# A two-layer gated cross-attention block: context halves made once, kept in DRAM and loaded by the second layer, and half-precision key and value products in the first

## The chip, the cores and the metric

One core of a Trainium2 chip runs the whole program. The metric is the device time of one execution in microseconds (us). The engines are named as the profile names them: PE (TensorE, matrix products and transposes), DVE (VectorE), ACT (ScalarE), POOL (GpSimd) and SP (SyncE, which here only issues transfers).

## The reference

The input is x, 8 sequences of 100 tokens by 128 features, and a context of 8 by 1444 rows by 128 features. Two layers run one after the other. Cut to the parts that matter here:

```python
# layer 0: self attention (16 heads of 8), then cross attention over the context
k = einsum('btd,hde->bhte', ctx, Wk2)          # 1444 keys per sequence, 16 heads x 8
v = einsum('btd,hde->bhte', ctx, Wv2)
scores = einsum('bhse,bhte->bhst', q, k) * 8 ** -0.5
o = einsum('bhst,bhte->bhse', softmax(scores), v)
# then a feed-forward block, one dense expert, layer norms, gates
# layer 1: cross attention over the same context, 16 heads of 64, with a mask
q, k, v = x @ Wq, ctx @ Wk, ctx @ Wv
y = softmax(q k^T * scale + mask) v @ Wo
# then a router with the 2 best of 8 experts
```

Both layers read the same context. The outputs are 32-bit.

## The kernel before, in words

The program is a chain of phases: setup, self attention, the first cross attention (`cross_attention_0_phase`), two dense phases (`feed_forward_phase` for "ffn" and "expert0"), the second cross attention (`cross_attention_1_phase`) and the experts. Each phase is one block in which every engine has its own instruction stream, and the streams are ordered by semaphores.

**Halves.** A 32-bit value is split into a 16-bit "high" part (a rounded copy) and a 16-bit "low" part (the value less its high part). A product of two such values is made as three 16-bit products: high by high, high by low and low by high.

**First cross attention.** It works a batch (one sequence) at a time, 8 of them, in `STEPS` = 24 steps. A step makes the scores of one of 12 context tiles (120 or 121 rows) for half of the heads (L823), ACT takes the exponential (L899), and two steps later PE multiplies by the values (L806). Between these, PE, ACT and DVE do 50 "side jobs" for the next batch, in the order of `JOBS0`, spread over the steps: 4 `tr` jobs turn the context (three transposes each, L765) and ACT copies them out as 32-bit `x0_contextT` (L865); 3 `k` jobs make keys from it in 32-bit products (L771), of which ACT keeps the high part (L861) and DVE the low one (L936); 4 `v` jobs make values (L775, ACT copies out at L876); 39 `n` jobs make provisional scores (L784) of which DVE takes the maximum (L942); the `m` job turns the negated maxima (L788), DVE copies them (L950), and SP moves them as one small row transfer (L659, `shift_rows`) into the queries `x0_queries`. The scores of the next batch begin with a wait for that transfer. The side jobs use three PSUM banks in turn ("lanes"); a bank is free again when its last reader is done.

SP issues, in this order for each batch: twelve transfers of keys (L651), two of context (L595, L597), the store of one expert's halves (L670), two loads of the next expert (L662, L664), and then waits for the maxima and issues the row (L659). POOL builds the masked queries (L698, L706) and splits one expert a batch into halves (L731, L733).

**Second cross attention.** Again 8 batches of 24 steps, 12 for each half of the heads ("unit"). A step has 8 score products (L1353, L1356), an exponential (L1420), a high part (L1426, ACT), a low part (L1506, DVE), 6 value products (L1320) and a running sum on POOL (L1265). Side jobs: `q` (queries, L1277), `n` (provisional scores L1291, maxima L1476), `m`, `sum` (16 small products, L1301), and, at steps 10 and 11 of each batch (`TURN_STEPS1`), 4 `tr` jobs that turn the next batch's context (L1285), after which ACT and DVE make the high and low part of the turned context (L1392, L1465) and of the context as loaded (`split_values`, L1380 and L1450). Two side banks are used in turn. For the first batch all of these run ahead of the first step.

## Time and profile before

| | |
|---|---|
| time, median of 3 runs | 1322.36 us (1320.95 to 1324.96) |
| time of the profiled execution | 1321.42 us |
| its span in the profile | 1319.3 us |
| busy share PE, DVE, ACT, POOL | 87%, 71%, 53%, 36% |
| mean granted clock of PE | 0.934 of full |
| first cross attention | about 102 to 432 us of the span |
| second cross attention | about 532 to 1184 us of the span |

Busy time counts how long an engine had an instruction in it. Matrix products overlap, so a PE that is busy all the time is not PE at its peak. The granted clock is 1.00 at 2.4 GHz and 0.50 at 1.2 GHz.

### The profile page before, as it was taken

What the parts mean: (1) busy time and instruction counts of PE and PEld (TensorE: products, weight loads), DVE (VectorE), ACT (ScalarE), POOL (GpSimd) and SP (SyncE); (2) the same over time, 40 slices, a digit from 0 to 9 for tenths busy, and PEclk for the clock granted to TensorE, in tenths of its full rate; (3) what the DMA queues carried; (4) which work ended last, traced back from release to release, by engine and by line L of the source; (5) the groups of instructions that cost most, each with busy time, mean ns of one, the idle gap of its engine ahead of it and who ended that gap; (6) DMA issues with size and microseconds to landing.
All of it is one profiled execution on the core that took longest, in us unless ns stands there. A gap on an engine that the chain in (4) does not pass through costs nothing. (4 is left out here: it accounts for less than half of the span.)

```text
span 1319.3 us, 24260 instructions
## 1 busy us (share of the span) xinstructions
PE 1141.8 (87%) x9378; PEld 762.4 (58%) x9378; DVE 931.1 (71%) x2072; ACT 695.7 (53%) x914; POOL 480.9 (36%) x306
## 2 busy tenths in 40 slices
PE   2858799999999544799999999999999999988597
PEld 1543555565555333466666766666666666668354
DVE  5856556677553455688778878877778777849666
ACT  1232566666667212266565755666656566650385
POOL 6107222211220100055556555565555556560000
PEclk9987799999999777699999999999999999989699
DMA  6003312233220220100101001010100000002040
GB/s 119 3 2 92 79 48 68 77 90 90 67 67 19 53 49 17 26 2 1 27 2 28 1 3 26 1 28 1 28 1 1 1 1 1 1 1 65 15 150 13
DMA packets 68039, 45.00 MB, mean 34 GB/s; under 512 B 28020, under 2 KB 61260, under 8 KB 67796
## 3 DMA queue, kind: packets, MB, share of 16 engines
q1 hardware_dynamic: 66316, 42.84, 13.0%
q8 instruction: 74, 1.21, 0.4%
q10 hardware_dynamic: 1608, 0.62, 0.2%
q14 instruction: 41, 0.34, 0.1%
HBM read 29.25 MB, written 4.63 MB: 26 GB/s over the span
## 5 line engine op out<-in xcount | busy, mean ns | idle before, releaser
L1265 POOL TENSOR_TENSOR x_sums<-x_sums,x_probs 120x800 f32<-120x800 f32 (+1 forms) x176 | 334.2, 1899 | 237.5 <-DVE x_probs_low L1506 236.8
L1420 ACT ACTIVATE x_probs<-psum,x_boost 120x800 f32<-120x800 f32 (+1 forms) x192 | 178.0, 927 | 237.8 <-PE psum L1356 237.7
L1476 DVE CUSTOM_DVE_ANT_0 x_junk<-psum,x_masked 100x480 f16<-100x480 f32 (+1 forms) x384 | 248.9, 657 | 55.8 <-PE psum L1291 45.4
L1506 DVE TENSOR_TENSOR x_probs_low<-x_probs,x_probs_high 120x800 f16<-120x800 f32 (+1 forms) x192 | 218.5, 1138 | 26.1 <-ACT x_probs_high L1426 22.8
L899 ACT ACTIVATE x_probs<-psum 120x800 f32<-120x800 f32 (+1 forms) x192 | 156.8, 837 | 101.5 <-PE psum L823 94.9
L942 DVE TENSOR_REDUCE x_max<-psum 128x1 f32<-128x480 f32 (+1 forms) x312 | 178.8, 649 | 27.9 <-PE psum L784 26.3
L1426 ACT ACTIVATE x_probs_high<-x_probs 120x800 f16<-120x800 f32 (+1 forms) x192 | 167.1, 870 | 6.2
L1291 PE MATMUL psum<-x_context_high,x_queries_high 128*100 128x480 f16 (+1 forms) x384 | 146.0, 384 | 12.6 <-DVE x_max L1476 11.9
L1320 PE MATMUL psum<-x_probs_high,x_values_high 120*128 120x400 f16 (+1 forms) x384 | 129.0, 336 | 1.6 <-DVE x_probs_low L1506 1.6
L1320 PE MATMUL psum<-x_probs_high,x_values_low 120*128 120x400 f16 (+1 forms) x384 | 127.9, 333 | 0.0
L1320 PE MATMUL psum<-x_probs_low,x_values_high 120*128 120x400 f16 (+1 forms) x384 | 127.8, 333 | 0.0
L784 PE MATMUL psum<-x_keys_high,x_queries_blocks 128*128 128x480 f16 (+1 forms) x312 | 109.2, 383 | 5.9 <-DVEq L939 3.5
L823 PE MATMUL psum<-x_queries,x_keys 97*120 97x400 f16 (+1 forms) x384 | 97.1, 340 | 7.3 <-DMA x_queries<-x_shift 7.3
L1353 PE MATMUL psum<-x_queries_high,x_context_high 128*120 128x400 f16 (+1 forms) x384 | 98.1, 337 | 2.1 <-DMA x_select<-x_shift 2.1
L1356 PE MATMUL psum<-x_select,x_masked 101*120 101x400 f16 (+1 forms) x384 | 98.9, 339 | 0.0
L1353 PE MATMUL psum<-x_queries_high,x_context_low 128*120 128x400 f16 (+1 forms) x384 | 98.2, 338 | 0.0
L1353 PE MATMUL psum<-x_queries_low,x_context_high 128*120 128x400 f16 (+1 forms) x384 | 97.8, 337 | 0.0
L706 POOL TENSOR_TENSOR x_queries<-x_queries_rows,group_mask 96x400 f16<-96x400 f16 x32 | 26.3, 852 | 181.2 <-PE psum L823 180.3
L168 PE MATMUL psum<-identity,normalised 100*128 100x100 f32 x48 | 9.5, 380 | 95.6 <-DVEq L1128 31.7
L806 PE MATMUL psum<-x_probs,x_values 120*32 120x100 f32 (+1 forms) x3072 | 85.8, 252 | 0.1
L1291 PEld LDWEIGHTS psum<-x_context_high,x_queries_high 128*100 128x100 f16 x384 | 48.1, 126 | 54.5 <-DVE x_max L1476 28.0
L806 PEld LDWEIGHTS psum<-x_probs,x_values 120*32 120x32 f32 (+1 forms) x3072 | 64.6, 109 | 22.9 <-issue 11.6
(224 smaller groups left out, 1721.5 us busy)
## 6 DMA issues: line engine op xcount, KB each, us to landing
context<-in_ctx SPq DMA_DIRECT2D x16, 480.0 KB
x_keys<-x_keys_high SPq DMA_DIRECT2D x64, 90.2 KB, 2.1
x_expert<-in_L_ffn_w SPq DMA_DIRECT2D x16, 256.0 KB, 5.8
expert_parts<-x_expert_halves SPq DMA_DIRECT2D x8, 512.0 KB, 6.7
expert_weights<-expert_parts SPq DMA_DIRECT2D x8, 512.0 KB, 5.5
context<-in_ctx SPq DMA_DIRECT2D x16, 242.0 KB
x_keys<-x_keys_low SPq DMA_DIRECT2D x32, 90.2 KB, 2.2
router_weight_rows<-router_rows SPq DMA_DIRECT2D x1, 2400.0 KB, 12.2
```

The source lines that it names most:

```text
L784: ins = nc.tensor.matmul(bank[:, 0:w], qbd[:, u, 128 * a:128 * a + 128], khigh[:, u, o:o + w], start=True, stop=True)
L806: ins = nc.tensor.matmul(ps[32 * g:32 * g + 32, ACC, j * S:(j + 1) * S], values[0:ROWS[t], u, t, G * j + g:G * j + g + 2, :].rearrange("p ...
L899: nc.scalar.activation(probs[0:ROWS[t], s % RING, :, :], ps[0:ROWS[t], 2 * half:2 * half + 2, 0:G * S], ACT.Exp, scale=SCALE0).then_inc(se ...
L942: nc.vector.tensor_reduce(mx[:, a, c:c + 1], bank[:, 0:w], AX_X, ALU.max).then_inc(free, 1)
L1265: ins = pool.tensor_tensor(dst, dst, src, ALU.add)
L1291: ins = nc.tensor.matmul(bank[0:S, 0:w], qhigh[:, unit, a * S:(a + 1) * S], chigh[:, u, o:o + w], start=True, stop=True)
L1320: ins = nc.tensor.matmul(ps[:, ACC + c, 0:HALF], left[0:ROWS[t], u, t, :], right[0:ROWS[t], v % HALF_RING, c * HALF:(c + 1) * HALF], start ...
L1353: nc.tensor.matmul(ps[0:r, 2 * (s % 2) + c, 0:HALF], left[:, u, o:o + r], right[:, unit, HALF * c:HALF * (c + 1)], start=(k == 0), stop=False)
L1420: nc.scalar.activation(halves(probs[0:r, s % RING, :], HALF), ps[0:r, 2 * (s % 2):2 * (s % 2) + 2, 0:HALF], ACT.Exp, bias=boost[0:r, 0:1], ...
L1426: nc.scalar.activation(phigh[0:r, s % HALF_RING, :], probs[0:r, s % RING, :], ACT.Copy).then_inc(sem("x1_probs_high_ready"), 1)
L1476: nc.vector.tensor_tensor_reduce(junk[:, scratch, 0:w], bank[0:S, 0:w], masked[0:S, u, o:o + w], 1.0, -3.0e38, ALU.add, ALU.max, mx[:, a, ...
L1506: nc.vector.tensor_tensor(plow[0:r, s % HALF_RING, :], probs[0:r, s % RING, :], phigh[0:r, s % HALF_RING, :], ALU.subtract).then_inc(sem(" ...
```

## The change

In the first cross attention the turned context is kept as a high and a low half (`chigh`, `clow`) instead of one 32-bit copy. The `k` and `v` jobs become three 16-bit products, with halves of the two weights that POOL makes during self attention. POOL also splits each context tile as loaded (`split_tiles`). SP stores all four halves in DRAM (`turned_parts`, `tile_parts`). In the second cross attention the `tr` jobs and the splits of the context are gone; SP loads the four halves (`load_parts`), for the first two batches in the "ffn" phase. Loads of the mask become a part of their own.

```diff
-TURN_STEPS1 = (10, 10, 11, 11)
-TURNS1 = [("tr", q, 0) for q in range(TT // TG)]
...
+    core.vparts = core.ctx[:, :, :, :].rearrange("p u t d -> p (u t d)").bitcast(F16).rearrange(
+        "p (r u t d) -> p r u t d", r=2, u=2, t=TT)
+    core.w2_parts = {n: sb(f"parts_{n}", [D, 2, 128], F16) for n in ("Wk2", "Wv2")}
...
+                pool.wait_ge(sem("cross_weights_loaded"), 48)
+                for n, parts in core.w2_parts.items():
+                    raw = core.wraw[n][:, :, :].rearrange("d h e -> d (h e)")
+                    link(nc.gpsimd.tensor_copy(parts[:, 0, :], raw))
+                    link(nc.gpsimd.tensor_tensor(parts[:, 1, :], raw, parts[:, 0, :], ALU.subtract))
...
+def move_tiles(eng, part, tiles, moved, store):
+    part = part.rearrange("p (t d) -> p t d", d=D)
+    for span in (slice(0, TALL), slice(TALL, TT)):
+        r = ROWS[span.start]
+        here, there = tiles[0:r, span, :], part[0:r, span, :]
+        eng.dma_start(there if store else here, here if store else there).then_inc(moved, 16)
...
@@ first cross attention, SP @@
                 def load_context(b, u):
+                    sp.wait_ge(sem("x0_tiles_split"), b - 1)
                     load_context_tiles(core, sp, b, u, sem(f"x0_context_loaded{u}"))
+                def store_turned(n):
+                    sp.wait_ge(sem("x0_contextT_ready"), TT // TG * (n + 1))
+                    for r, half in enumerate((chigh, clow)):
+                        sp.dma_start(core.turned_parts[n, r, :, :], half).then_inc(sem("x0_turned_stored"), 16)
+                def store_tiles(n):
+                    sp.wait_ge(sem("x0_tiles_split"), n + 1)
+                    for r in range(2):
+                        move_tiles(sp, core.tile_parts[n, r, :, :], tile_halves[:, r, :, :], sem("x0_tiles_stored"), True)
...
                 stack_keys(0, 0)
+                store_turned(0)
+                shift_rows(0, 0)
                 load_context(2, 0)
-                shift_rows(0, 0)
...
+                store_tiles(0)
+                for n in range(1, NB):
                     stack_keys(n, n % 2)
+                    store_turned(n)
+                    if n < NB - 2:
+                        load_context(n + 2, n % 2)
+                    store_tiles(n)
                     store_expert(n - 1)
                     load_expert(n)
                     shift_rows(n, n % 2)
...
@@ POOL @@
+                def split_tiles(n, u):
+                    pool.wait_ge(sem(f"x0_context_loaded{u}"), 16 * (n - u) + 32)
+                    if n:
+                        pool.wait_ge(sem("x0_tiles_stored"), 64 * n)
+                    high, low = tile_halves[:, 0, :, :], tile_halves[:, 1, :, :]
+                    for tiles in (slice(0, TALL), slice(TALL, TT)):
+                        r = ROWS[tiles.start]
+                        link(pool.tensor_copy(high[0:r, tiles, :], ctx[0:r, u, tiles, :]))
+                    for tiles in (slice(0, TALL), slice(TALL, TT)):
+                        r = ROWS[tiles.start]
+                        link(pool.tensor_tensor(low[0:r, tiles, :], ctx[0:r, u, tiles, :], high[0:r, tiles, :],
+                                                ALU.subtract))
+                    pool.sem_inc(sem("x0_tiles_split"), 1)
...
                     stacks(n, n % 2)
+                    split_tiles(n, n % 2)
                     split_expert(n - 1)
...
@@ PE, k and v jobs @@
-                        ins = nc.tensor.matmul(bank[:, 0:w], core.wraw["Wk2"][:, :, :].rearrange("d h e -> d (h e)"),
-                                               ctxT[:, o:o + w], start=True, stop=True)
+                        wk = core.w2_parts["Wk2"]
+                        for r, (left, right) in enumerate(((0, chigh), (1, chigh), (0, clow))):
+                            ins = nc.tensor.matmul(bank[:, 0:w], wk[:, left, :], right[:, o:o + w],
+                                                   start=(r == 0), stop=(r == 2))
...
+                            for r, (left, right) in enumerate(((chigh, 0), (chigh, 1), (clow, 0))):
+                                ins = nc.tensor.matmul(bank[0:ROWS[t], D * (t % TG):D * (t % TG + 1)],
+                                                       left[:, OFF[t]:OFF[t] + ROWS[t]], wv[:, right, :],
+                                                       start=(r == 0), stop=(r == 2), skip_group_check=True)
...
@@ ACT, tr job @@
-                        nc.scalar.activation(ctxT[:, o:o + w], bank[:, 0:w], ACT.Copy
-                                             ).then_inc(sem("x0_contextT_ready"), 1)
-                        act.wait_ge(sem("x0_contextT_ready"), TT // TG * n + a + 1)
-                        act.sem_inc(free, 1)
+                        if a == 0 and n:
+                            act.wait_ge(sem("x0_turned_stored"), 32 * n)
+                        nc.scalar.activation(chigh[:, o:o + w], bank[:, 0:w], ACT.Copy
+                                             ).then_inc(sem("x0_turned_high"), 1)
...
@@ DVE, tr job @@
+                    if kind == "tr":
+                        if a == 0 and n:
+                            dve.wait_ge(sem("x0_turned_stored"), 32 * n)
+                        dve.wait_ge(sem("x0_turned_high"), TT // TG * n + a + 1)
+                        o, w = OFF[TG * a], sum(ROWS[TG * a:TG * a + TG])
+                        nc.vector.tensor_tensor(clow[:, o:o + w], bank[:, 0:w], chigh[:, o:o + w], ALU.subtract
+                                                ).then_inc(sem("x0_contextT_ready"), 1)
+                        dve.wait_ge(sem("x0_contextT_ready"), TT // TG * n + a + 1)
+                        dve.sem_inc(free, 1)
...
@@ ffn phase and second cross attention, SP @@
+def load_parts(core, eng, b):
+    u, loaded = b % 2, core.sem(f"x1_parts_loaded{b % 2}")
+    for r, turned in enumerate((core.chigh, core.clow)):
+        eng.dma_start(turned[:, u, :], core.turned_parts[b, r, :, :]).then_inc(loaded, 16)
+        move_tiles(eng, core.tile_parts[b, r, :, :], core.vparts[:, r, u, :, :], loaded, False)
...
+                for b in range(NB):
+                    if b >= 1 and b + 1 < NB:
+                        load(b + 1)
+                    if b + 2 < NB:
+                        sp.wait_ge(sem("x1_mask_ready"), b + 1)
+                        load_mask(core, sp, b + 2)
+                    shift_rows(b, 1)
+                    if b + 1 < NB:
+                        shift_rows(b + 1, 0)
```

The last `load(b + 1)` waits for the value products of batch b - 1 and then calls `load_parts`. In the second cross attention the first `n` job of a batch waits for `x1_parts_loaded`, and both `split_values` functions, the `tr` branches of PE, ACT and DVE, and the wait of the first value product for the split are removed.

## Rows read from the trace of the kernel before

**Rows 1.** Busy time by stretch: one batch of the first attention, one half batch of the second.

```profile
255.00:294.00 39.00, 35.94 (x515) 22.11 (x516) 24.81 (x44) 25.04 (x38) 9.71 (x8) 1.00 0.30 76
668.36:709.01 40.65, 39.75 (x244) 27.63 (x243) 33.35 (x72) 26.85 (x35) 21.77 (x13) 1.00 0.00 1
```

**Rows 2.** Timeline of one batch, first attention: start, us, engine, line, count, [idle before].

```profile
255.33 0.55 PE L823 MATMUL psum<-x_queries,x_keys 97*121 97x400 f16 x2 [0.68 <-DMA x_queries<-x_shift]
...
259.21 0.47 ACT L865 ACTIVATE x_contextT<-psum 128x360 f32<-128x360 f32 x1
259.82 1.05 PE L771 MATMUL psum<-x_contextT,raw_Wk 128*128 128x484 f32 x2 [1.25 <-ACT x_contextT L865]
...
260.90 0.57 ACT L861 ACTIVATE x_keys_high<-psum 128x484 f16<-128x484 f32 x1 [1.23 <-PE psum L771]
...
261.62 0.66 DVE L936 TENSOR_TENSOR x_keys_low<-psum,x_keys_high 128x484 f16<-128x484 f32 x1 [8.29 <-ACT x_keys_high L861]
...
266.14 1.57 PE L775 MATMUL psum<-raw_Wv,x_contextT 128*121 128x128 f32 x12
...
270.97 20.05 DVE L942 TENSOR_REDUCE x_max<-psum 128x1 f32<-128x484 f32 x35 [3.74 <-PE psum L784]
...
300.21 0.66 DVE L936 TENSOR_TENSOR x_keys_low<-psum,x_keys_high 128x484 f16<-128x484 f32 x1 [8.29 <-ACT x_keys_high L861]
```

**Rows 3.** Fastest 16-bit products with a weight load each, in self attention.

```profile
46.27 0.35 PE L409 MATMUL psum<-self_keys,self_query_blocks 128*100 128x100 f16 x4
```

**Rows 4.** Low part of turned context on DVE, second attention: count, busy, mean ns.

```profile
L1465 DVE TENSOR_TENSOR x_context_low<-psum,x_context_high 128x363 f16<-128x363 f32 x8 | 4.3, 539 | 15.3 <-ACT x_context_high L1392 10.7 <-PE psum L1285 4.6
```

**Rows 5.** POOL and SP in the same batch of the first attention.

```profile
257.32 1.04 POOL L731 CAST x_expert_halves<-x_expert 128x1024 f16<-128x1024 f32 x1
258.44 2.12 POOL L733 TENSOR_TENSOR x_expert_halves<-x_expert,x_expert_halves 128x1024 f16<-128x1024 f32 x1
...
264.74 0.55 SPq L651 DMA_DIRECT2D x_keys<-x_keys_high  x1
...
291.95 0.84 SPq L659 DMA_DIRECT2D x_queries<-x_shift  x1
```

**Rows 6.** Transfers in that batch; the last two columns are DMA share and GB/s.

```profile
276.00:280.00 4.00, 3.99 (x48) 1.91 (x45) 4.00 (x8) 2.55 (x4) 0.00 (x0) 1.00 1.05 275
...
284.00:288.00 4.00, 3.99 (x48) 2.09 (x47) 4.00 (x8) 2.36 (x3) 0.00 (x0) 1.00 0.00 0
```

**Rows 7.** PE at steps 22, 2, (sums), 3, 10, 22, second attention.

```profile
628.82 0.50 PE L1353 MATMUL psum<-x_queries_high,x_context_high 128*120 128x400 f16 x2
...
640.74 0.50 PE L1353 MATMUL psum<-x_queries_high,x_context_high 128*121 128x400 f16 x2
...
644.93 1.57 PE L1301 MATMUL psum<-x_ones,x_sums 121*100 121x1 f32 x16 [0.18 <-DVE x_max L1476]
646.37 0.53 PE L1353 MATMUL psum<-x_queries_high,x_context_high 128*121 128x400 f16 x2
...
666.91 0.50 PE L1353 MATMUL psum<-x_queries_high,x_context_high 128*120 128x400 f16 x2
...
706.55 0.50 PE L1353 MATMUL psum<-x_queries_high,x_context_high 128*120 128x400 f16 x2
```

**Rows 8.** DVE and POOL in step 2 and 3 of the same batch.

```profile
641.67 2.05 DVE L1506 TENSOR_TENSOR x_probs_low<-x_probs,x_probs_high 121x800 f16<-121x800 f32 x1
...
645.53 1.00 DVE L1506 TENSOR_TENSOR x_probs_low<-x_probs,x_probs_high 121x800 f16<-121x800 f32 x1
...
641.49 1.40 POOL L1246 TENSOR_SCALAR x_masked<-x_mask_raw 100x1444 f16<-100x1444 uint8 x1
```

**Rows 9.** PE ahead of the first step of the second attention.

```profile
531.94 2.64 PE L1285 MATMUL psum<-identity,context 121*128 121x121 f32 x12 [1.44 <-PEq L1039]
...
537.40 1.40 PE L1291 MATMUL psum<-x_context_high,x_queries_high 128*100 128x484 f16 x6 [0.69 <-ACT x_queries_high L1392]
```

**Rows 10.** The same half of an earlier batch; the third column from the end is the granted clock.

```profile
588.95:631.28 42.33, 41.43 (x245) 28.40 (x244) 33.35 (x72) 26.84 (x35) 21.77 (x13) 0.96 0.00 1
```

More of the change, by code:

```diff
@@ L692, in _ @@
             def _(pool):
+                link = chain(core, pool, "pool_steps")
                 for u in range(2):
@@ L1052, in _ @@
                 for b in range(2):
-                    load_layer1_batch(core, sp, b, b)
+                    load_mask(core, sp, b)
+                sp.wait_ge(sem("x0_turned_stored"), 32 * NB)
+                sp.wait_ge(sem("x0_tiles_stored"), 64 * NB)
+                for b in range(2):
+                    load_parts(core, sp, b)
             else:
@@ L1142, in side_order_1 @@
             order.append((s, *JOBS1[k], s // TT, 1 - s // TT))
-        if s < TT:
-            order += [(s, *TURNS1[k], 1, 0) for k, at in enumerate(TURN_STEPS1) if at == s]
     assert len(order) % SIDES1 == 0
@@ L1191, in cross_attention_1_phase @@
         first_order, full_order = side_order_1(True, False), side_order_1(False, False)
[L1192 to L1193 removed]
+        early_splits = count(early_jobs, ("q",))
+        batch_splits = sum(o[1] == "q" for o in full_order)
         unit_splits = count(JOBS1, ("q",))
@@ L1225, in _ @@
                 shift_rows(0, 0)
-                def batch(b, u):
-                    load(b + 2, u)
-                    shift_rows(b, 1)
-                    shift_rows(b + 1, 0)
-                for b in range(NB - 2):
-                    batch(b, b % 2)
-                shift_rows(NB - 2, 1)
-                shift_rows(NB - 1, 0)
-                shift_rows(NB - 1, 1)
+                for b in range(NB):
[4 more added lines that the diff above has]
+                        load_mask(core, sp, b + 2)
+                    shift_rows(b, 1)
+                    if b + 1 < NB:
+                        shift_rows(b + 1, 0)
             @block.gpsimd
@@ L1860, in program @@
         core.ones = core.sb("x1_ones", [128, 1])
+        core.chigh, core.clow = (core.sb(f"context_turned_{n}", [D, 2, T], F16) for n in ("high", "low"))
         core.boost = core.sb("x1_boost", [128, 1])
```

129 lines of the change are left out of this document (42 added, 87 removed).

## The prediction

> **What bounds the kernel now.** I read the time by stage first. The change touches the two cross attentions, which are 330 and 652 us of the span of 1319. The phases between them are chains of small DVE steps, and nothing in them is changed but which transfers SP issues.
>
> In the first attention the stage table shows PE busy for 35.9 of 39 us and DVE for 24.8 [rows 1]. That looks like a PE bound, so I read the timeline of one batch. It repeats to 0.01 us: the first low part of the keys starts at 261.62 and at 300.21, a period of 38.59 us [rows 2]. DVE's stream explains the whole period. It sits idle 8.29 us, until the first keys come. It then makes three low parts and four maxima, idles 3.74 us while PE makes values, and takes 35 maxima back to back in 20.05 us. It ends with the negated maxima and the row that SP sends. In those 20 us DVE is the bound and PE has slack. In the two idle stretches it is a chain over PE and ACT. So a faster PE helps here only if it shortens the 8.29 or the 3.74. The next batch's first scores wait for the row (PE idle 0.68), which closes the loop.
>
> In the second attention I took the start of each step's first score product. From step 22 of one batch to step 10 of the next, 12 steps without context turns, it is 666.91 - 628.82 = 38.09 us. The next 12 steps, with the turns, take 706.55 - 666.91 = 39.64 us [rows 7]. PE is busy 39.75 of 40.65 us in a stretch of that half [rows 1]. This stage is bound by PE.
>
> **First attention, part by part.** The clock is at full speed in every row used here.
>
> *The low part of the turned context* is new on DVE, four a batch. The same operation in the second attention takes 0.54 us [rows 4]. DVE is idle in these 8.29 us, so its load costs nothing, but it stands in the chain: the `k` jobs waited for ACT's fourth copy (259.21 + 0.47, PE starts at 259.82, [rows 2]) and now wait for the low part behind it. Also the fourth `tr` job starts later, since its bank is freed by DVE and not by ACT; that stays under ACT's exponential, which runs before the fourth copy. I add 0.54 and 0.06 for the hand-over: 0.6 us.
>
> *Key products.* A 32-bit product shows as two records, 1.05 us for the first chunk with its latency [rows 2]. The 16-bit ones start every (0.35 - 0.21) / 3 = 0.047 us for 100 columns with a new weight load each, 0.21 being the length of one [rows 3]; that is 0.00047 us a column, 0.68 us for three times 484. The chunk took 0.88 us to the next instruction, so the first high part comes 0.2 to 0.25 earlier. Chain so far: +0.35 us. The second and third keys are held by ACT's other work and follow the first.
>
> *Value products.* Twelve records take 1.57 us, 0.13 each [rows 2]. There are 24, so 3.1 us, all of it ahead of the 35 maxima. In their place come 36 products of 128 columns, 36 x 0.060 = 2.2 us. That shortens the 3.74 by 0.9 us, provided ACT's copies keep up; each is 0.5 us.
>
> Sum: 0.35 - 0.9, about -0.5 us a batch, and seven batches have side jobs: **-3.5 us**. If the low part is fully hidden it is -1.1 a batch, -8. If ACT eats the value saving it is +0.6, +4. The first batch's own jobs run ahead of the loop; there the same chain costs +0.4 once, and PE works far ahead of DVE, so nothing comes back.
>
> *POOL's splits.* 1024 columns cost 1.04 and 2.12 us [rows 5], so 1536 cost 1.6 + 3.2 = 4.8 us a batch. POOL is busy 9.7 of 39 us [rows 1]. The expert's split moves from 257.3 to about 262.5 and ends near 265.5; SP first wants it after the key transfers, at about 273. The masked queries behind it are wanted a batch later. Cost nothing; without that cover every us beyond 8 would be one. The four small weight splits in self attention sit where POOL waits for DVE; nothing.
>
> *Stores.* Six more issues a batch at about 0.6 us each (as at 264.74, [rows 5]) put SP's last big issue near 281 instead of 277. The row is issued at 291.95, so 10 us of cover are left. Bytes: four halves of 128 x 1444 x 2 bytes, 1.48 MB, at the 275 GB/s of the busiest stretch is 5.4 us, and the transfers are idle from 284 to 288 [rows 6]. Cost nothing. The new waits (ACT and DVE for the store of the previous turned halves, SP for the split tiles) are satisfied a good part of a batch early: the turned store goes out near 274 and is wanted at 294. Behind SP's wait stand the expert transfers and the row.
>
> **Second attention.** *Ahead of the first step* the 12 transposes go; they run at half clock, 2.64 us with latency [rows 9]. The queries move up by 2.4 us, but PE will by then have worked 2.4 us less, so I let more of them run at half clock. The chain of provisional scores, which starts at 537.40, then starts about **1.7 us** earlier. Bounds 1 and 2.4. The value splits of that batch lay under the wait for the row: nothing.
>
> *In the loop*, seven turn halves. What goes: 12 transposes of 0.1 us on PE (half of 2.64 / 12, [rows 9]), four copies and 1.6 us of splits on ACT, four low parts and 1.9 us of splits on DVE. The two halves do the same otherwise, except that POOL's mask of the next batch falls into the half without turns. First term: 39.64 - 38.09 = 1.55 us. Second: in the half without turns, steps 2 to 3 take 646.37 - 640.74 = 5.63 us, against about 4.35 that PE's own work there comes to, an estimate: 14 products of 0.17 (0.50 for two less 0.33 of latency for one), three wider ones of 0.2 and the small sums, 1.4 (1.57 less latency, [rows 7]). DVE is what is late there: its low part takes 2.05 us while the mask runs on POOL, and 1.00 a step later [rows 8]. Freed of turns, the other half has neither that nor the splits in front of it, so I take half of the 1.28, 0.65 us. Together 2.2 us, times seven: **-15.4 us**. Bounds: PE's 1.25 alone, -9; the whole stall gone, 2.8 each, -20.
>
> *Clock.* The same half takes 42.33 us at a mean clock of 0.96 in one batch and 40.65 at 1.00 in another [rows 1, 10]: a dip to 1.2 GHz costs 1.7 us. Cutting the loop into stretches of 3 us, I count five such dips, rows 10 holding the first; four lie in turn halves, right after the step with the small sums, where PE idles for DVE. With less idling I expect about three left, **-3.4 us**; from none lost to all, 0 to -8.5.
>
> *Loads.* 1.48 MB a batch at 5.4 us, issued after step 2 and wanted at step 12, some 30 us later: nothing. In "ffn" they replace loads of the 32-bit context, again long before use.
>
> **Sum.** -3.5 + 0.4 - 1.7 - 15.4 - 3.4 = -23.6. From the profiled execution's 1321.4 this gives 1297.8; that execution is 0.9 below the median of 1322.4. I say **1298 us**.
>
> **Rivals.**
> 1. *Slower: the row behind the stores.* The row of maxima shares the queue with 1.48 MB of new stores. If those are still moving at 292, the row lands later by up to 5.4 us in each of seven batches, +38: 1298 + 38 = 1336. It decides from 23.6 / 7 = 3.4 us a batch. For it: the loop already waits 0.68 us for the row, and the transfers run at share 1.05 from 276 to 280. Against: 10 us between SP's last big issue and the row, and idle transfers from 284. Chance 6%. The Trainium skill, DMA: Bandwidth & Descriptors, "Queues, rings and completion order", says that one issuer's transfers share a ring on each transfer engine and are consumed in ring order; by that rule queued stores would hold the row, and no row here shows whether they do.
> 2. *Small gain.* Only PE's own transposes are saved (-9), the low part costs the full 0.6 a batch (+4), the dips stay: 1321.4 - 9 - 1.7 + 4.4 = 1315. For it: steps are held by several engines at once. Chance 13%.
> 3. *POOL holds DVE.* The splits on POOL fall at 257 to 262, just where DVE makes the new low parts and the first keys. DVE's low part in the second attention doubled beside a POOL operation [rows 8]. If the same happens here, up to 2.1 us, POOL's longest [rows 5], is added in seven batches: 1298 + 15 = 1313. Against: the first low part of the keys takes 0.66 in a batch where POOL works beside it. Chance 3%. The Trainium skill, SBUF — State Buffer, "SBUF: two separate sides", gives DVE and POOL an exclusive port pair, which a DVE operation wants when both its inputs are in SBUF; the new low parts read PSUM, so by that rule this rival is empty, and the trace agrees as far as the 0.66 goes.
> 4. *Larger gain.* Stall and dips all go, 1321.4 - 20 - 8.5 - 1.7 - 4 = 1287. Chance 7%.
> 5. *No change*: the turn halves are paced by something that stays. Then 1320. Against it stands the difference of 1.55 us between the halves. Chance 3%.
>
> **How the numbers follow.** The forecast has 68%. Its own range is 1290 to 1306. The range for 8 in 10, 1286 to 1313, takes in rival 4, and most of rivals 2 and 3; it leaves out rivals 1 and 5 and the edges. About 0.3% is what a measurement of this kernel tells from no change; by that, faster is 68 + 13 + 3 + 7 = 91%, same 3%, slower 6%.
>
> **What would show it.** In the new trace: the period of the first attention near 38.1 us, with DVE's idle stretches near 8.6 and 3.0 instead of 8.29 and 3.74; steps 10 to 22 of the second attention at 37.3 to 37.6 us in batches without a dip; the first step of it at 1.7 us less from the phase's start; PE idle before the row still below 1 us. I am wrong if that last idle grows (rival 1), if steps 10 to 22 stay above 38.4 (rival 2), or if low parts in the first attention take over 1 us (rival 3). The clock dips are the term I can least place.

## The result, and the profile after

| | before | changed |
|---|---|---|
| time, median | 1322.72 us (1320.95 to 1324.96, 4 runs) | 1299.22 us (1296.43 to 1302.71, 4 runs) |
| profiled execution, its span | 1321.42, 1319.3 us | 1296.43, 1294.7 us |
| busy share PE, DVE, ACT, POOL | 87%, 71%, 53%, 36% | 86%, 72%, 52%, 40% |

The ratio is 0.982, with a 95% interval of 0.9804 to 0.9837. Forecast were 1298 us and a range of 1286 to 1313. Five more runs of the same kernel gave 1295.45 to 1297.49. With both lots the median of nine is 1297.0.

The total is right, but its terms are not all right. Here is the span of both profiled executions, cut at the same events. "The row" is the small transfer of maxima, and its cast is DVE's last operation before it (`x_shift`); a period runs from one cast to the next. A "dip" is a stretch of the second attention's loop in which PE's granted clock fell to 1.2 GHz.

| stretch | forecast | profiled |
|---|---|---|
| first attention's own jobs, to its first row of maxima | +0.4 | +1.1 |
| its seven periods | -3.5 | -0.9 |
| from the last of them to the second attention's phase | 0 | -0.8 |
| ahead of the second attention's first step | -1.7 | -1.1 |
| seven turn halves, apart from dips | -15.4 | -16.7 |
| clock dips in the loop, five before and one now | -3.4 | -6.8 |
| rest of the loop, and the experts | 0 | +0.6 |
| sum | -23.6 | -24.6 |

*Second attention.* The starts of PE's first score product at steps 22, 2, 3, 10, 14, 15 and 22 of the changed kernel, to be read beside [rows 7]:

```profile
623.58 0.50 PE L1414 MATMUL psum<-x_queries_high,context_turned_high 128*120 128x400 f16 x2
...
635.50 0.50 PE L1414 MATMUL psum<-x_queries_high,context_turned_high 128*121 128x400 f16 x2
...
641.13 0.53 PE L1414 MATMUL psum<-x_queries_high,context_turned_high 128*121 128x400 f16 x2
...
661.67 0.50 PE L1414 MATMUL psum<-x_queries_high,context_turned_high 128*120 128x400 f16 x2
...
673.60 0.50 PE L1414 MATMUL psum<-x_queries_high,context_turned_high 128*121 128x400 f16 x2
...
678.38 0.53 PE L1414 MATMUL psum<-x_queries_high,context_turned_high 128*121 128x400 f16 x2
...
698.92 0.50 PE L1414 MATMUL psum<-x_queries_high,context_turned_high 128*120 128x400 f16 x2
```

The half without turns still takes 38.09 us. The turn half takes 37.25, where it took 39.64. Its step with the small sums (the "sums step", 14 to 15) takes 678.38 - 673.60 = 4.78 us; before, in the same batch, it took 5.89 (rows in the section on DVE's splits). The sums step of the other half (2 to 3) keeps its 5.63 us.

*Stages.* One batch of the first attention, the two halves above, and the one dip left in the loop; the columns are those of [rows 1], the clock third from the end:

```profile
252.99:291.41 38.42, 34.69 (x530) 21.10 (x531) 26.95 (x49) 24.63 (x38) 14.25 (x11) 1.00 0.40 116
623.58:661.67 38.09, 37.24 (x226) 25.93 (x225) 30.98 (x65) 23.25 (x29) 22.89 (x14) 1.00 0.15 43
661.67:698.92 37.25, 37.05 (x226) 25.94 (x225) 30.07 (x65) 23.26 (x29) 21.55 (x13) 1.00 0.01 1
942.00:945.00 3.00, 3.00 (x23) 2.44 (x23) 1.38 (x4) 0.00 (x0) 2.08 (x2) 0.84 0.68 191
945.00:948.00 3.00, 3.00 (x11) 1.55 (x10) 1.34 (x4) 1.80 (x2) 0.12 (x1) 0.59 0.07 23
```

*First attention.* The timeline of one batch, as [rows 2] of before:

```profile
255.24 0.55 PE L872 MATMUL psum<-x_queries,x_keys 97*121 97x400 f16 x2 [0.65 <-DMA x_queries<-x_shift]
...
258.39 0.47 ACT L916 ACTIVATE context_turned_high<-psum 128x360 f16<-128x360 f32 x1
...
257.17 0.54 DVE L985 TENSOR_TENSOR context_turned_low<-psum,context_turned_high 128x363 f16<-128x363 f32 x1 [3.90 <-ACT context_turned_high L916]
258.31 0.53 DVE L985 TENSOR_TENSOR context_turned_low<-psum,context_turned_high 128x361 f16<-128x361 f32 x1 [0.60 <-ACT context_turned_high L916]
...
259.82 0.53 DVE L985 TENSOR_TENSOR context_turned_low<-psum,context_turned_high 128x360 f16<-128x360 f32 x1 [0.22 <-DVE context_turned_low L985]
...
260.50 0.57 PE L819 MATMUL psum<-context_turned_high,parts_Wk 128*128 128x484 f16 x2 [1.32 <-DVE context_turned_low L985]
...
262.02 0.66 DVE L994 TENSOR_TENSOR x_keys_low<-psum,x_keys_high 128x484 f16<-128x484 f32 x1 [1.67 <-ACT x_keys_high L910]
...
270.72 20.05 DVE L1000 TENSOR_REDUCE x_max<-psum 128x1 f32<-128x484 f32 x35 [3.10 <-PE psum L833]
```

The last low part begins 0.96 us after ACT's last copy is done, because the last three stand in a row on DVE, 0.76 us apart. The first keys' low part starts 262.02 - 252.99 = 9.03 us after the row's cast in this batch, 8.67 in the batch before it, and 261.62 - 253.05 = 8.57 in the kernel before. DVE's idle time ahead of the 35 maxima is 3.10 us, not 3.74. So the period is 38.42 or 38.05 us in turn, where it was 38.60. Two differ: the first one, 39.95 (40.36 before), and the one from 291.41 on, 39.80. In that one the row is late: the first scores start 3.75 us after the cast instead of 2.25, and PE's clock is at 0.50 from 295.5 to 298.9 us.

### The profile page after: what moved, and what is told of

Its sections match the earlier page's. It is cut to its first block and busy times, and to the rows that moved or that the text cites. A ratio compares the mean times of both kernels' runs of the same rounds, so it can differ in the third digit from the quotient of the medians.

```text
span 1294.7 us, 24337 instructions
## 1 busy us (share of the span) xinstructions
PE 1115.7 (86%) x9402; PEld 745.2 (58%) x9402; DVE 926.0 (72%) x2056; ACT 672.1 (52%) x866; POOL 521.9 (40%) x342
## 3 DMA queue, kind: packets, MB, share of 16 engines
q8 instruction: 74, 1.21, 0.4%
## 5 line engine op out<-in xcount | busy, mean ns | idle before, releaser
L1541 DVE TENSOR_TENSOR x_probs_low<-x_probs,x_probs_high 120x800 f16<-120x800 f32 (+1 forms) x192 | 224.6, 1170 | 35.9 <-ACT x_probs_high L1476 33.7
L1381 PE MATMUL psum<-x_probs_high,context 120*128 120x400 f16 (+1 forms) x768 | 246.1, 333 | 1.6 <-DVE x_probs_low L1541 1.6
L1354 PE MATMUL psum<-context_turned_high,x_queries_high 128*100 128x480 f16 (+1 forms) x384 | 144.2, 382 | 7.5 <-DVE x_max L1512 6.6
L1381 PE MATMUL psum<-x_probs_low,context 120*128 120x400 f16 (+1 forms) x384 | 127.4, 332 | 0.0
L1381 PEld LDWEIGHTS psum<-x_probs_high,context 120*128 120x128 f16 (+1 forms) x768 | 74.8, 97 | 48.8 <-DVE x_probs_low L1541 2.4
L1414 PE MATMUL psum<-x_queries_high,context_turned_high 128*120 128x400 f16 (+1 forms) x384 | 97.7, 336 | 2.1 <-DMA x_select<-x_shift 2.1
L1414 PE MATMUL psum<-x_queries_high,context_turned_low 128*120 128x400 f16 (+1 forms) x384 | 96.8, 334 | 0.0
L1414 PE MATMUL psum<-x_queries_low,context_turned_high 128*120 128x400 f16 (+1 forms) x384 | 96.6, 333 | 0.0
L1354 PEld LDWEIGHTS psum<-context_turned_high,x_queries_high 128*100 128x100 f16 x384 | 48.2, 126 | 42.4 <-DVE x_max L1512 17.4
```

Source lines behind the costliest of these rows:

```text
L1354: ins = nc.tensor.matmul(bank[0:S, 0:w], qhigh[:, unit, a * S:(a + 1) * S], chigh[:, u, o:o + w], start=True, stop=True)
L1381: ins = nc.tensor.matmul(ps[:, ACC + c, 0:HALF], left[0:ROWS[t], u, t, :], right[0:ROWS[t], v % HALF_RING, c * HALF:(c + 1) * HALF], start ...
L1414: nc.tensor.matmul(ps[0:r, 2 * (s % 2) + c, 0:HALF], left[:, u, o:o + r], right[:, unit, HALF * c:HALF * (c + 1)], start=(k == 0), stop=False)
L1541: nc.vector.tensor_tensor(plow[0:r, s % HALF_RING, :], probs[0:r, s % RING, :], phigh[0:r, s % HALF_RING, :], ALU.subtract).then_inc(sem(" ...
```

## The experiments

"Halves" are 12 steps of the second attention from step 10 (turn half) or from step 22. Dips are counted in pieces of 3 us. A row is "late" where the scores that wait for it start 0.5 us or more later after the cast than in other batches. All ratios are to the kernel before.

### The first attention's part alone

```diff
+    core.w2_parts = {n: sb(f"parts_{n}", [D, 2, 128], F16) for n in ("Wk2", "Wv2")}
-        ctxT = sb("x0_contextT", [D, T])
+        chigh_t, clow_t = (sb(f"x0_context_turned_{n}", [D, T], F16) for n in ("high", "low"))
...
```

> The kernel before with the first attention's part of the change alone: turned context kept as halves, key and value products in 16 bits, the two weight splits on POOL. No stores, no splits of the tiles as loaded, and the second attention as before. My theory after reading the trace of the changed kernel: the first attention gives nothing that a measurement can tell. Its start-up chain costs about 1.1 us, four of seven periods lose 0.5 and three 0.2, and there is no late row since nothing new is on the queue. So 1322.7 + 1.1 - 2.5 = about 1321 us, ratio 0.999, between 1319 and 1324. The recorded prediction's sum for this part was -3.1, so 1319.6. Rival: the stores and POOL's splits were what held the first attention in the changed kernel; without them the period falls to about 38.1 in every batch or lower and the whole to 1317 or less.

Measured: 1326.43 us, ratio 1.0036 (1.0023 to 1.0049). It is slower, which neither side had. Its trace is 6.9 us longer than that of the kernel before. Half of this, 3.5 us, lies in the loop of the second attention, where the code is the same but the clock dips seven times and not five; it says nothing of the first attention. Of the rest, 2.7 us are there at the first row's cast, at 138.11 us, 0.3 come up to the last one and 0.4 ahead of that loop. Two rows came late. Behind the first period (39.67), those without a late row are 38.41 and 38.04, as in the changed kernel, though nothing is stored here and POOL splits no tiles. The start shows why the own jobs cost more than the forecast 0.4 us. First the kernel before, then this one, PE between the turns and the keys:

```profile
108.00 2.66 PE L771 MATMUL psum<-x_contextT,raw_Wk 128*128 128x484 f32 x6 [1.54 <-ACT x_contextT L865]
```

```profile
109.65 0.97 PE L780 MATMUL psum<-x_context_turned_high,parts_Wk 128*128 128x484 f16 x2 [3.18 <-DVE x_context_turned_low L942]
...
110.41 0.61 PE L780 MATMUL psum<-x_context_turned_low,parts_Wk 128*128 128x484 f16 x1
```

PE waits for the low parts, 3.18 us instead of 1.54. Behind that wait its clock is at 0.50, so a product of 484 columns takes 0.40 us and not 0.20. In the trace of the changed kernel the keys start at the same 109.66, but the transposes before them end 1.1 us later, so PE idles 2.10, and it is at 1.00 from 108 us on; there the own jobs cost 1.1. Which of the two happens is not fixed by this kernel: the run with the values spread, further down, has the changed kernel's code up to here, and its trace shows a wait of 3.22 us and 0.50 behind it.

### No stores

```diff
-                    store_turned(n)
-                    store_tiles(n)
...
-                    split_tiles(n, n % 2)
```

> The changed kernel, but only batch 0's halves are stored and only its tiles are split on POOL; the second attention loads batch 0's halves for every batch, so this leaves out seven of eight stores and splits (its output is that of another context). My theory: stores and splits cost what shows in one late row, some 1.4 us, and otherwise nothing. So 1299.2 - 1.5 = about 1298 us, with every period of the first attention at 38.4 or less and no row later than the others. Rival (the row behind the stores, one queue): they cost more than 3 us in all, the time falls to 1295 or less, and the idle time ahead of each batch's first scores is shorter in all batches.

Measured: 1297.28 us (1296.28 to 1298.07), beside 1297.0 for the nine runs of the changed kernel. Seven eighths of the stores and of POOL's splits cost nothing that shows. A late row is still there, which the expectation ruled out, at 332.06 us, where nothing is stored:

```profile
332.06 0.55 PE L868 MATMUL psum<-x_queries,x_keys 97*121 97x400 f16 x2 [1.76 <-DMA x_queries<-x_shift]
```

### PE's transposes alone put back

```diff
+                    elif kind == "tr":
+                        for t in range(TG * a, TG * a + TG):
+                            ins = nc.tensor.transpose(bank[:, o:o + ROWS[t]], core.ident[0:ROWS[t], :], ...)
```

> The changed kernel with twelve 32-bit transposes put back on PE at steps 10 and 11 of each batch but the last of the second attention, of the identity and into the side banks; nothing reads them, ACT and DVE get no work of theirs. It tells what of the 2.39 us saved in each turn half was PE's. By the recorded prediction's first bound PE's share is 1.25 us: halves of 38.5 instead of 37.25, so 1299.2 + 7 x 1.25 = 1308 us, and one or two clock dips more would add 1.7 each. Rival: DVE and ACT held the step, PE's transposes fill its idle time, the halves stay at 37.3 to 37.5 and the time at 1299 to 1301. Second rival: PE's part is the whole, then the halves are at 39.6 and the time at 1316.

Measured: 1311.91 us, ratio 0.9925 (0.9912 to 0.9938). The turn halves are 38.46 us: PE's share of the 2.39 is 1.21, as the first bound had it. But 7 x 1.21 = 8.5 us is not the 14.9 measured over 1297.0. The rest is dips: five in the loop against one, four more at 1.7 us, 6.8. All five come at the sums step of the half without turns. Steps 14 to 15 stay at the changed kernel's length:

```profile
675.99 0.50 PE L1423 MATMUL psum<-x_queries_high,context_turned_high 128*121 128x400 f16 x2
...
680.78 0.53 PE L1423 MATMUL psum<-x_queries_high,context_turned_high 128*121 128x400 f16 x2
```

### DVE's splits left out, then ACT's too

```diff
                 def split_values(n, u):
                     dve.wait_ge(sem("x1_values_high_ready"), n + 1)
+                    if n > 1:
+                        dve.sem_inc(sem("x1_values_split"), 1)
+                        return
```

> The kernel before, without DVE's low parts of the context tiles in batches 2 to 7 of the second attention (it leaves these out; the value products use those of batches 0 and 1). PE's and ACT's work stays. With only PE's transposes put back the turn halves took 38.46 against 37.25 without them and 39.64 before, so 1.18 us of the 2.39 is ACT's and DVE's. Theory, the recorded prediction's: DVE's splits stand in front of its low parts of the probabilities and these are late at step 14; then six turn halves fall by about 1.1 to 38.5, 1322.5 - 7 = about 1316 us. Rival: ACT's copies are late, or DVE's four low parts of the turned context; then the halves stay at 39.5 or more and the time above 1320.

> As the last, and without ACT's copies of the context tiles in batches 2 to 7 too (both splits are left out). If DVE's splits are the cause, this adds nothing: within 1 us of the run before, about 1316 us, halves at 38.5. If ACT's 1.6 us of copies are, the halves fall here and not there, to 38.5 and 1315 us. If both stay at 39.6, it is the turned halves' own work on the two engines.

Measured: 1319.92 us (0.9961, 0.9942 to 0.9979), and 1315.23 us (0.9922, 0.9893 to 0.995). The turn halves are 38.79 and 38.46 us. Steps 14 and 15 of the same batch: the kernel before, without DVE's splits, and without both:

```profile
680.12 0.50 PE L1353 MATMUL psum<-x_queries_high,x_context_high 128*121 128x400 f16 x2
...
686.01 0.53 PE L1353 MATMUL psum<-x_queries_high,x_context_high 128*121 128x400 f16 x2
```

```profile
680.51 0.50 PE L1353 MATMUL psum<-x_queries_high,x_context_high 128*121 128x400 f16 x2
...
685.64 0.66 PE L1353 MATMUL psum<-x_queries_high,x_context_high 128*121 128x400 f16 x2
```

```profile
680.58 0.50 PE L1353 MATMUL psum<-x_queries_high,x_context_high 128*121 128x400 f16 x2
...
685.36 0.53 PE L1353 MATMUL psum<-x_queries_high,x_context_high 128*121 128x400 f16 x2
```

That is 5.89, 5.13 and 4.78 us. Of the second term DVE's splits are about 0.8 us and ACT's copies 0.35. The copies and low parts of the turned context cost nothing there. The first run stays above the 1316 that was expected, and gains less than 6 x 0.85, since it has seven dips, two more than before. The second has five, one of them twice as long: the half with it takes 41.79 us.

### Half-precision products in place of the transposes

```diff
-                            ins = nc.tensor.transpose(...)
+                        for _ in range(1 if a == 3 else 2):
+                            ins = nc.tensor.matmul(bank[:, 0:HALF], core.ident16[:, :], qhigh[:, 0, 0:HALF], ...)
```

> The changed kernel with seven 16-bit products of 400 columns at steps 10 and 11 of the second attention in place of the twelve 32-bit transposes of the run that put only PE's transposes back; nothing reads them. They take 7 x 0.17 = 1.2 us, as the transposes did. That run had five stretches of the loop at half clock, against one in the changed kernel, and so had both runs of the kernel before without its splits; so PE's work in steps 10 and 11 brings the dips, not its idling for DVE. Theory: it is the amount of work, so the dips come back: halves of 38.45 and 39.8, 1311 us as in that run. Rival: it is the transposes in 32 bits themselves; then one or two dips, halves of 38.45 and 38.1, about 1305 us.

Measured: 1312.43 us, ratio 0.9927 (0.9913 to 0.9941). The turn halves are 38.40 us and there are five dips again, all in halves without turns, which then take 39.8 to 39.9 instead of 38.1 to 38.3. So it is not the 32-bit transposes themselves. Nor does it take PE's idling at step 14: in this run, in the one with PE's transposes alone and in the one without either split that step is short, and there are five dips all the same. But the other sums step, 2 to 3, still idles in all three. Here are the two sums steps of one batch, first before, then with PE's transposes alone (length, then PE's busy time):

```profile
640.74:646.37 5.63, 4.79 (x35) 3.33 (x33) 5.55 (x12) 3.18 (x5) 4.02 (x3) 1.00 0.01 3
680.12:686.01 5.89, 4.99 (x35) 3.29 (x33) 5.82 (x13) 3.11 (x5) 3.06 (x3) 1.00 0.02 3
```

```profile
637.89:643.51 5.62, 4.78 (x34) 3.35 (x33) 4.72 (x9) 1.98 (x3) 3.77 (x3) 1.00 0.90 258
675.99:680.78 4.79, 4.59 (x35) 3.34 (x33) 4.68 (x12) 3.18 (x5) 2.67 (x2) 1.00 0.01 3
```

PE idles 0.84 and 0.90 us in the first pair, 0.84 and 0.20 in the second. The 14 traces hold 40 dips in this loop. All begin in or right behind a sums step, 39 of them one in which PE idled 0.84 us or more, one (without DVE's splits) one with 0.34, and none one with 0.20. Before, four of five stand at step 14 or 15. With that step short, in the three runs, they stand at step 2 or 3, apart from one in a batch whose splits were left in. What these runs share is 1.2 us more work of PE in steps 10 and 11. It also shifts the time at which every later sums step comes. Whether the work or the shift brings the dips, and whether they would stay with the idling of step 2 gone as well, no run tells.

### The value jobs spread

```diff
-         + [("n", h, c) for c in range(1) for h in range(4)] + [("v", q, 0) for q in range(TT // TG)]
-         + [("n", h, c) for c in range(NC) for h in range(QB) if c or h >= 4] + [("m", 0, 0)])
+         + amid([("n", h, c) for c in range(NC) for h in range(QB)], [("v", q, 0) for q in range(TT // TG)])
+         + [("m", 0, 0)])
```

> The changed kernel with the four value jobs of the first attention spread among the provisional scores, one behind each eighth score from the seventh, instead of standing together ahead of the 35 maxima. Nothing is left out. In the changed kernel DVE idles 3.1 us there while PE makes values. If that idle time is on the path as the prediction has it (DVE's stream sets the period), spreading them takes most of it away: the period falls from 38.3 to about 35.5, and 7 x 2.8 = 20 us go: 1280 us. Rival: PE or ACT's exponentials set the batch and DVE's idle time moves to another place: period at 37.5 or more, 1294 us or more.

Measured: 1300.84 us, ratio 0.9852 (0.9835 to 0.9869). The rival holds. DVE's idle 3.10 us is gone as one piece and comes back in small ones: in all, DVE idles 3.23 us among the 39 maxima, against 3.30 in the changed kernel. The undisturbed periods are 38.34 and 38.7 us:

```profile
216.55:254.89 38.34, 34.80 (x530) 21.02 (x531) 27.32 (x49) 24.52 (x38) 14.24 (x11) 1.00 0.42 116
```

```profile
233.31 4.64 DVE L1011 TENSOR_REDUCE x_max<-psum 128x1 f32<-128x484 f32 x8 [0.79 <-PE psum L844]
238.54 2.35 DVE L1011 TENSOR_REDUCE x_max<-psum 128x1 f32<-128x480 f32 x4 [0.60 <-PE psum L844]
```

DVE now waits for PE. PE has 34.8 us of work in 38.3 and is the bound, apart from its own idle time at the start of the batch: in the changed kernel 0.65 for the row, 0.76 for a side bank, 0.95 to 1.32 for the low parts, 0.84 for a bank again.

### The turns ahead of the row, and the first keys early

```diff
                             if s == 0:
+                                for k in [] if last else range(TURNED_AHEAD):
+                                    job(k, b + 1, 1 - u)
                                 pe.wait_ge(sem("x0_shift_loaded"), 16 * (b + 1))
```

> The changed kernel with the first three turning jobs of the first attention moved ahead of the wait for the row, on PE and on ACT. Nothing is left out. Theory after the run with spread values: PE is the bound of that stage, 34.7 of 38.05 us, and what is left is its idle time at the batch's start: 0.65 for the row, 0.76 for a side bank, 0.95 for the low parts, 0.84 for a bank again. Moving the turns fills the first and takes most of the second and third: period 36.4 to 36.9 instead of 38.05 to 38.42, seven times 1.6, 1299.2 - 11 = about 1288 us. Rival: DVE is the bound (its block of 35 maxima, 20.05 us, stays, and its wait of 3.1): then the period stays above 37.8 and the time above 1296.

Measured: 1286.76 us, ratio 0.9713 (0.9684 to 0.9742), periods of 36.84 and 36.95 us. The first low part of the keys starts 7.55 or 7.43 us after the cast instead of 9.03 or 8.67, and that is the whole gain of 1.48 or 1.22 us. Behind it DVE's stream is as it was, 3.10 us idle and then 35 maxima.

```diff
-JOBS0 = ([("tr", q, 0) for q in range(TT // TG)] + [("k", c, 0) for c in range(NC)]
+JOBS0 = ([("tr", q, 0) for q in range(3)] + [("k", 0, 0), ("tr", 3, 0)] + [("k", c, 0) for c in range(1, NC)]
...
-                        if a == 0:
-                            pe.wait_ge(sem("x0_contextT_ready"), TT // TG * (n + 1))
+                        pe.wait_ge(sem("x0_contextT_ready"), TT // TG * n + a + 2)
```

> As the run with the turns ahead, and the first key job is put ahead of the fourth turning job and waits for the low parts of its own columns alone (two of four), the second for three. Nothing is left out. Theory: the chain from turns to keys is shorter by one low part and its hand-over at least, 0.75 us, so period 35.8 to 36.2 and about 1284 us; the first batch's own jobs, which cost 1.1 to 2.4 us in the changed kernel, get most of that back. Rival: ACT's exponentials between the copies set the keys, and nothing comes on top of the run with the turns ahead: within 2 us of it.

Measured: 1280.13 us, ratio 0.9661 (0.9634 to 0.9687), periods of 36.24 and 36.61 us. PE in one batch start of it, where no row is late: the wait for the row is gone, and 0.79 us for the low parts is the longest left.

```profile
210.80 1.15 PE L812 MATMUL psum<-identity,context 121*128 121x121 f32 x9
211.78 0.84 PE L874 MATMUL psum<-x_queries,x_keys 97*121 97x400 f16 x4
213.42 0.57 PE L819 MATMUL psum<-context_turned_high,parts_Wk 128*128 128x484 f16 x2 [0.79 <-DVE context_turned_low L991]
...
216.77 0.56 PE L819 MATMUL psum<-context_turned_high,parts_Wk 128*128 128x480 f16 x2 [0.35 <-DVE context_turned_low L991]
```

### The mask later, and the values first

```diff
-                        if s == 1 and not last:
+                        if s == 6 and not last:
                             additive_mask(b + 1, 1 - u)
```

> As the run with the first key job early, and POOL makes the next batch's mask at step 6 of the second attention instead of step 1. Nothing is left out. In the half without turns, steps 2 to 3 take 5.63 us where the same step with no mask beside it takes 4.78 in the changed kernel; DVE's low part takes 2.05 us beside the mask. Theory: these 0.85 us go in seven batches, 1280.1 - 6 = about 1274 us, halves of 37.25 instead of 38.10. Rival: the mask lengthens DVE's low part wherever it is put and each step has as little room, so it costs the same at step 6: 1280 us.

Measured: 1278.94 us, ratio 0.9675 (0.9659 to 0.9691). The sums step fell as expected, from 5.63 to 4.79 us, but step 7 to 8 took 3.96 instead of 2.99, and the half is 38.23. The rival holds: POOL's mask costs about as much at either place. The loop of this trace has no dip, that of the run with the keys early had one; the 1.2 us between the medians are no more than that. Steps 2, 3, 7 and 8 of this kernel:

```profile
620.07 0.50 PE L1420 MATMUL psum<-x_queries_high,context_turned_high 128*121 128x400 f16 x2
...
624.86 0.53 PE L1420 MATMUL psum<-x_queries_high,context_turned_high 128*121 128x400 f16 x2
...
636.85 0.50 PE L1420 MATMUL psum<-x_queries_high,context_turned_high 128*120 128x400 f16 x2
...
640.81 0.50 PE L1420 MATMUL psum<-x_queries_high,context_turned_high 128*120 128x400 f16 x2
```

```diff
-                        for k in share(mine, 0, 2):
+                        for k in share(mine, 0, 2) if s != 1 else []:
...
-                        for k in share(mine, 1, 2):
+                        for k in share(mine, 1, 2) if s != 1 else mine:
```

> As the run with the mask later, and in step 1 of the first attention PE makes the value products of the batch before ahead of the key job, so that it works (0.82 us) while it now idles 0.79 to 1.15 us for the low parts. Nothing is left out. Theory (PE's idle time at the start of the batch is what is left to gain there): 0.8 us a batch, period 35.5 to 35.8, 5 us less than the run before, about 1269 us. Rival: the keys come later by it and DVE's block of maxima with them, nothing gained: within 2 us of that run.

Measured: 1278.87 us (1275.79 to 1281.87), ratio 0.9674 (0.9653 to 0.9695). The periods fell to 35.68 and 36.05 us, 0.6 each, and the second attention reached the same step near its end (the first of the last half) 3.05 us earlier in the trace. Yet the medians are equal, where 1269 was expected. What follows the second attention, whose code is the same, took 5.5 us longer in this trace, at a clock of 0.63 and 0.81 where the other had 0.86 and 1.00:

```profile
1199.32:1211.32 12.00, 8.45 (x25) 3.85 (x26) 4.15 (x12) 5.18 (x7) 0.00 (x0) 0.63 0.33 104
1211.32:1223.32 12.00, 12.00 (x59) 6.38 (x59) 6.46 (x7) 6.79 (x8) 0.00 (x0) 0.81 0.59 216
```

Its four runs are two near 1276 and two near 1281. Whether the pairs are this difference is open; the trace is of one near 1281.

### The changed kernel again

> The changed kernel once more, unchanged, for its spread and a second trace: four runs so far gave 1296.4, 1297.0, 1301.5 and 1302.7. Expected 1299 us. One batch of the first attention in four or five traces had its row 1.5 us late, in kernels with and without stores. If the stores do not matter, this trace has none to two such rows, and in the same stretch of the span (290 to 336 us), with an instruction fetch of 0.02 MB in the moment that the row is under way.

Measured: 1296.58 us, ratio 0.9809 (0.9793 to 0.9826). Every half is within 0.02 us of the first trace, the one dip is at the same place, and again one row is late, in the same batch. It comes 1.0 us late here, with no fall of the clock behind it, and the period is 39.09 us and not 39.80. In the first trace that row's transfer has this beside it, in 3.5 us from the cast on:

```profile
q8 instruction: 1, 0.02, 2.6%
q1 hardware_dynamic: 26, 0.00, 0.6%
```

The 26 packets are the row. In this trace too the late row has such an instruction fetch beside it; but the same fetch also lies beside rows that were on time, one at 175.79 us of the kernel before among them. That it causes the lateness is not shown. The lateness goes with the new first attention, stores or not: all 11 traces that have it hold one late row or two, and the three with the old one (before, and without its splits) none. Why is open.

## Why the prediction was right, and where only its sum was

*Turn halves.* The mechanism held and both sizes were near: PE's transposes 1.21 us by experiment against an estimate of 1.25 to 1.55, the sums step 1.11 against 0.65. DVE's splits in front of its low parts are most of that, as written; ACT's copies, whose effect on the step the text did not cost, are a third. The term that was mis-sized is "I take half of the 1.28", 0.65 us: the 1.28 was read at the other half's sums step of 5.63, while the turn half's took 5.89. The stall in the other half, 5.63 us, goes with POOL's mask, and moving the mask moved the stall along.

*Clock.* Five dips became one, -6.8 instead of -3.4. The place that the prediction gave them held, a sums step in which PE idles for DVE (39 of 40). What failed is that less of this idling alone would take two away: with it gone at step 14 and PE's extra work kept, there were five again, at the step that still idles; with PE's work taken away as well, none or one. The loops of all traces with that work hold five to seven dips, so this is not noise, but what the work does to the clock was not shown.

*First attention.* The form of the sum held: where no row was late the period fell by 0.18 or 0.55 us, which is the first keys' 0.46 or 0.10 later and the idle stretch's 0.64 shorter. Its terms were off. The saving of the value products was 0.64 us of the 0.9. The low parts were costed at one, 0.6, with the faster keys to take off 0.25, +0.35 in all; it is +0.46 in half the batches, where the second low part waits 0.60 us and not 0.22, and +0.10 in the others. Why they differ is open; stores and POOL's splits are not in it. The rest of the shortfall is the late row, which was priced at nothing: with the fall of the clock behind it, it is 1.4 of the missing 2.6 us. In the second trace it is 0.7, and the seven periods come to -1.5.

What failed in the reading is "in those 20 us DVE is the bound and PE has slack". In the kernel before, PE was busy for 20.02 of these 20.05 us (the first busy time is PE's):

```profile
270.97:291.02 20.05, 20.02 (x308) 11.31 (x311) 19.99 (x35) 12.41 (x16) 0.00 (x0) 1.00 0.43 115
```

Spreading the values removed DVE's idle stretch and gained nothing: behind the first keys PE is as full as DVE, and DVE's idle time is PE's work in another place. The turns ahead of the row and the early keys, which gained 10 and then 17 us over 1297.0, don't decide between the two readings. They fill PE's idle time at the batch's start, and they also bring the first keys forward, which the prediction's "only if it shortens the 8.29" covers.

*The own jobs* cost 1.1 us in the changed kernel and 2.7 in the first attention's part alone, not 0.4. All four low parts are in that chain, and in some traces PE runs at half clock behind the wait.

*Ahead of the second attention* it was 1.1 us, inside the bounds of 1 and 2.4. The 16 query products now run at half clock throughout, 3.71 us where they took 2.34:

```profile
531.31 3.71 PE L1346 MATMUL psum<-xT,merged_qk 128*128 128x100 f32 x16 [1.36 <-PEq L1111]
...
535.66 6.22 PE L1354 MATMUL psum<-context_turned_high,x_queries_high 128*100 128x484 f16 x14 [0.64 <-issue]
```

*Rivals.* The first, the row behind the stores, is refuted: without stores the time is the same. One row is late in the new kernel all the same, but so it is without stores. The rule that the prediction named beside this rival, that one issuer's transfers are consumed in ring order (the Trainium skill, DMA: Bandwidth & Descriptors, "Queues, rings and completion order"), is neither borne out nor contradicted. Nothing moves any more from 249 us on, and the row is issued at 253.30 in the batch below (last column GB/s, DMA share ahead of it):

```profile
246.00:249.00 3.00, 2.99 (x42) 1.53 (x41) 3.00 (x7) 2.02 (x3) 0.00 (x0) 1.00 0.44 143
249.00:252.00 3.00, 2.99 (x47) 1.79 (x50) 3.00 (x6) 1.85 (x3) 0.00 (x0) 1.00 0.00 0
```

The third is refuted too: the new low parts take 0.53 us with POOL's splits beside them. The small-gain rival had three parts, and none came true whole; nearest was the first attention, which gave 0.9 us and cost 1.1 at its start. What was missing there, 3.3 us with the start, was made up for by the 3.4 more that the dips gave. The fourth, 1287, had both the dips and the stall going whole: the dips nearly did, but the sums step gave 1.11 us. The fifth, no change, is refuted. So 1298 was right partly by luck. In the trace of the changed kernel the first attention comes to +0.2 us, and the gain is the second attention's, with the two stretches ahead of it.

## What to carry to other kernels

When one engine is busy 92% of a period and another's stream seems to explain all of it, move the second engine's idle time before believing that the first has slack. Here moving it gained nothing. A low part that replaces a plain copy puts a second engine into the chain, so let each consumer wait for its own columns and not for the last piece. That and an earlier turn were worth 17 us, about as much as the whole work saved in the loop: 1280.1 us, and 1278.9 with the last two edits, ratio 0.967.

## What the runs showed of the hardware that was not expected

In a loop that PE bounds (busy 37.05 of 37.25 us), its clock fell to 1.2 GHz in or right behind steps in which it idled 0.84 to 1.20 us in all, once 0.34, and never behind a sums step with 0.20. Work of 1.2 us put on PE went with four more such falls, of 1.7 us each, in steps that come later, for 32-bit transposes and for 16-bit products alike: that nearly doubled the price of the work. How the work brings them is open.

Ahead of the first keys the clock went both ways. In two traces the transposes ran at full clock, and behind a wait of 3.18 or 3.22 us the keys ran at half clock. In the trace of the changed kernel the transposes ran at half clock (2.61 us for twelve), and behind a wait of 2.10 us the keys ran at full clock.
